# Four last images of an attention and mixture-of-experts kernel: a pair of buffers each, x1 added in place, stores by halves

## The diff under test

The whole of `arena_a` is now four pairs of buffers for the rows of `expert_out`, one pair for each of the last four images. All eight loads are issued one after the other, each pair with a semaphore of its own. The sum of an image with x1 is written over x1 in `x1_all` where there was a separate output buffer. Each image of the last four is stored in two halves of 512 columns, each as soon as it is added. The loads, sums and stores of the first 12 images are as before.

```diff
--- before.py
+++ after.py
@@ -119,8 +119,7 @@
         arena_a = sb("arena_a", [P, PRING * HALF])
         probs = arena_a[:, :].rearrange("p (u t) -> p u t", u=PRING)
         w1_all = arena_a[:, :].rearrange("p (e h) -> p e h", e=E)
-        late_y = arena_a[:, 0:4 * T].rearrange("p (s k j d) -> p s k j d", s=2, k=2, j=TB)
-        late_o = arena_a[:, 4 * T:6 * T].rearrange("p (s t) -> p s t", s=2)
+        late_y = arena_a[:, :].rearrange("p (s k j d) -> p s k j d", s=B - EARLY, k=2, j=TB)
 
 
         arena_b = sb("arena_b", [P, 2 * G * LAYERS * T], F32R)
@@ -231,14 +230,14 @@
 
         def y_of(b, k):
             if b >= EARLY:
-                return late_y[:, b % 2, k]
+                return late_y[:, b - EARLY, k]
             if b % 2 == 0:
                 return (tok, xt)[k][:, :, :]
             return v_rows if k == 0 else flat_rows[:, 0:T].rearrange("p (j d) -> p j d", j=TB)
 
         def o_of(b):
             if b >= EARLY:
-                return late_o[:, b % 2, :]
+                return x1_all[:, b, :]
             return res[:, :] if b % 2 == 0 else flat_rows[:, T:2 * T]
 
         def ps_y(b, half):
@@ -321,6 +320,7 @@
         y_scaled = sem("y_scaled")
         y_stored = [sem(f"y_stored{s}") for s in range(WR)]
         y_loaded = [sem(f"y_loaded{s}") for s in range(2)]
+        late_loaded = [sem(f"late_loaded{s}") for s in range(B - EARLY)]
         y_summed = sem("y_summed")
         yt_psum = sem("yt_psum")
         out_ready = sem("out_ready")
@@ -467,10 +467,12 @@
                 sp.dma_start(blk_in[:, s, :], sorted_rows[bass.ds(row, P), :]).then_inc(blk_loaded[s], 16)
 
             def load_y(b):
-                wait(sp, yt_psum, 2 * (b - 1) if b < EARLY else 2 * (b - 1) if b > EARLY + 1 else 0)
+                if b < EARLY:
+                    wait(sp, yt_psum, 2 * (b - 1))
                 for k in range(2):
                     sp.dma_start(y_of(b, k), expert_out[k * B * T + b * T:k * B * T + (b + 1) * T, :].rearrange(
-                        "(j p) d -> p j d", p=P)).then_inc(y_loaded[b % 2], 16)
+                        "(j p) d -> p j d", p=P)).then_inc(
+                            y_loaded[b % 2] if b < EARLY else late_loaded[b - EARLY], 16)
 
             def store_out(b):
                 wait(sp, out_ready, 2 * (b + 1))
@@ -501,11 +503,13 @@
                 sp.wait_ge(y_stored[s], 16 * (BLOCKS // WR))
             for b in range(EARLY, B):
                 load_y(b)
-                if b > EARLY:
-                    store_out(b - 1)
-            store_out(B - 1)
+            for b in range(EARLY, B):
+                for half in range(2):
+                    cols = slice(half * HALF, (half + 1) * HALF)
+                    sp.wait_ge(out_ready, 2 * b + half + 1)
+                    sp.dma_start(out_v[b, :, cols], o_of(b)[:, cols]).then_inc(out_stored[b % 2], 16)
             for s in range(2):
-                sp.wait_ge(out_stored[s], 16 * (B // 2))
+                sp.wait_ge(out_stored[s], 16 * (B // 2) + 16 * (B - EARLY) // 2)
 
 
         @block.gpsimd
@@ -1321,12 +1325,16 @@
                 nc.vector.tensor_copy(blk_dest[:, s % WR:s % WR + 1], blk_in[:, s, C:C + 1].bitcast(I32)).then_inc(dest_copied, 1)
 
             def sum_y(b):
-                wait(dve, y_loaded[b % 2], 32 * (b // 2 + 1))
+                if b < EARLY:
+                    wait(dve, y_loaded[b % 2], 32 * (b // 2 + 1))
+                else:
+                    dve.wait_ge(late_loaded[b - EARLY], 32)
                 nc.vector.tensor_tensor(out=y_of(b, 0), in0=y_of(b, 0), in1=y_of(b, 1),
                                         op=ALU.add).then_inc(y_summed, 1)
 
             def add_x1(b, half):
-                wait(dve, out_stored[b % 2], 16 * (b // 2))
+                if b < EARLY:
+                    wait(dve, out_stored[b % 2], 16 * (b // 2))
                 wait(dve, yt_psum, 2 * b + half + 1)
                 cols = slice(half * HALF, (half + 1) * HALF)
                 nc.vector.tensor_tensor(out=o_of(b)[:, cols], in0=ps_y(b, half), in1=x1_all[:, b, cols],
```

## What the kernel has to compute

```python
x = x + conv_ref(_ln_c(x), Wq, Wk, Wv, Wproj, bproj)      # attention, 8 heads of 16, over 1024 positions
t = _to_tokens(x)                                         # (16, 1024, 128)
t = t + ffn_ref(_ln_t(t), w_gating, w1, w2)               # two experts of 16 per token
x = _from_tokens(t, x)
# ffn_ref:
dispatch, combine, loss = top2_gating(x, w_gating)        # at most 256 tokens an expert and image
hidden = relu(einsum('ebcd,edh->ebch', einsum('bnd,bnec->ebcd', x, dispatch), w1))
output = einsum('ebcd,bnec->bnd', einsum('ebch,ehd->ebcd', hidden, w2), combine)
```

## Baseline

| what | value |
|---|---|
| time, median of 3 runs | 2387.88 us (2384.68 to 2392.95) |
| profiled execution, its own time | 2377.1 us |
| profiled execution, span | 2375.2 us, 49241 instructions |
| granted TensorE clock, mean | 0.975 |
| TensorE matmul busy | 2119.9 us (89%) |
| VectorE busy | 1846.1 us (78%) |
| ScalarE busy | 1542.5 us (65%) |
| GpSimd busy | 1041.2 us (44%) |
| mean DMA traffic over the span | 72 GB/s |

### One profiled run, no edit

How to read it: one execution, slowest core, us unless ns; L and a number is a source line. 1 busy time by engine, 2 the same in 40 slices (tenths; PEclk the granted TensorE clock), 3 DMA queues, 4 the chain that set the end, 5 groups by cost and what they waited for, 6 DMA issues and landing times. The chain is left out here.

```text
span 2375.2 us, 49241 instructions
## 1 busy us (share of the span) xinstructions
PE 2119.9 (89%) x14610; PEld 1161.0 (49%) x14610; DVE 1846.1 (78%) x4351; ACT 1542.5 (65%) x3153; POOL 1041.2 (44%) x1630
## 2 busy tenths in 40 slices
PE   6999999898999999899999999999846999999994
PEld 3333333333333333333333333333326999999994
DVE  6898989989998999999899998999733554445573
ACT  1677777767677777767777777777723665556551
POOL 3204544443444445344444434444344555555542
PEclk9999999999999999999999999999968999999997
DMA  4223323132323323232332313223052222222684
GB/s 121 46 41 59 62 49 72 35 66 48 64 57 57 68 41 68 41 63 53 65 62 49 70 36 65 54 53 63 17 181 72 70 70 67 67 70 70 177 248 133
DMA packets 134693, 170.57 MB, mean 72 GB/s; under 512 B 31118, under 2 KB 101140, under 8 KB 134450
## 3 DMA queue, kind: packets, MB, share of 16 engines
q1 hardware_dynamic: 117618, 134.24, 26.4%
q0 software_dynamic: 16896, 34.12, 4.1%
HBM read 64.86 MB, written 48.86 MB: 48 GB/s over the span
## 5 line engine op out<-in xcount | busy, mean ns | idle before, releaser
L952 DVE TENSOR_REDUCE sb_m_red<-banks 128x1 f32<-128x512 f32 x2048 | 1325.9, 678 | 152.4 <-PE banks L1415 144.1
L795 ACT ACTIVATE sb_arena_a<-banks 128x512 f32<-128x512 f32 x2048 | 1115.3, 599 | 446.4 <-PE banks L1439 406.8
L1415 PE MATMUL banks<-sb_arena_b 62*128 62x512 f32 x2048 | 814.4, 467 | 105.1 <-DVE sb_m_red L952 91.2
L1439 PE MATMUL banks<-sb_arena_b 64*128 64x512 f32 x2048 | 806.4, 462 | 10.7 <-ACT sb_arena_a L795 5.7
L1415 PEld LDWEIGHTS banks<-sb_arena_b 62*128 62x128 f32 x2048 | 346.9, 187 | 769.8 <-DVE sb_m_red L952 637.3
L1456 PE MATMUL banks<-sb_arena_a,sb_arena_d 128*32 128x512 f32 x4096 | 550.7, 610 | 10.0 <-ACT sb_arena_a L795 4.2
L732 POOL DMA_INDIRECT sorted_rows<-sb_rows,sb_place x256 | 251.2, 981 | 341.3 <-PE banks L1439 306.2
L778 POOL DMA_INDIRECT expert_out<-sb_arena_d x272 | 274.2, 1008 | 268.5 <-DVE sb_arena_d L1321 178.6
L1439 PEld LDWEIGHTS banks<-sb_arena_b 64*128 64x128 f32 x2048 | 337.8, 185 | 32.0 <-ACT sb_arena_a L795 24.6
L1584 PE MATMUL banks<-sb_arena_d,sb_arena_c 128*128 128x128 f32 x2176 | 289.4, 276 | 1.3 <-ACT sb_arena_d L908 1.3
L1593 PE MATMUL banks<-sb_arena_c 128*128 128x128 f32 x2176 | 287.9, 275 | 2.6 <-ACT sb_arena_c L915 1.7
(11 more groups left out here) (185 smaller groups left out, 1617.3 us busy)
## 6 DMA issues: line engine op xcount, KB each, us to landing
sb_arena_b<-sb_arena_c SPq DMA_DIRECT2D x768, 64.0 KB, 2.3
sb_arena_d<-sorted_rows SPq DMA_DIRECT2D x272, 66.0 KB
sb_x_in<-in_x_dram SPq DMA_DIRECT2D x16, 512.0 KB, 3.8
sb_res<-in_x_dram SPq DMA_DIRECT2D x16, 512.0 KB, 3.6
sb_x_all<-sb_res SPq DMA_DIRECT2D x16, 512.0 KB, 3.1
expert_out<-sb_arena_d POOLq DMA_INDIRECT x272
sorted_rows<-sb_rows,sb_place POOLq DMA_INDIRECT x256
sb_arena_a<-in_L_ffn_w_dram SPq DMA_DIRECT2D x1, 4096.0 KB, 14.0
```

The source lines that it names most:

```text
L795: nc.scalar.activation(probs[:, u % PRING, :], ps_score[:, u % RING, :], ACT.Exp, scale=SCALE).then_inc(exp_done, 1)
L952: nc.vector.tensor_reduce(out=m_red[:, s % 2, at:at + 1], in_=ps_max[:, m % SLOTS % RING, :], axis=AX.X, op=ALU.max).then_inc(max_taken, 1)
L1415: nc.tensor.matmul(ps_max[:, m % SLOTS % RING, :], qs[rows_of, g, l, half * HALF + t * P:half * HALF + (t + 1) * P], ks[rows_of, g, l, kh ...
L1439: nc.tensor.matmul(ps_score[:, u % RING, :], ks[rows_of, g, l, i * P:(i + 1) * P], qs[rows_of, g, l, half * HALF:(half + 1) * HALF], start ...
```

## Measured

The kernel needs nearly the same time, 0.35% less.

The changed kernel takes 2378.73 us (median of 12 executions, 2367.54 to 2380.94), against 2389.56 us (median of 12, 2379.12 to 2393.91) for the kernel before, on the same chip. The ratio is 0.9965 with a 95% interval of 0.9949 to 0.9982: 0.35% faster, about 8.4 us, with 4 to 12 us inside the interval. The two medians by themselves lie 10.8 us apart, which is inside it too. The forecast was 2377 us and a gain of 11 us.

What follows compares the result with a forecast made beforehand. The load queue, at about 290 GB/s, was to become the limit at the end: fourth pair at 2356.2, ready at 2360.2, last store 3, end at 2363.2, 12 us earlier. Taking 11 us off 2387.9 gave 2377 us, range 2371 to 2384.

Steps and rivals of the forecast that it cites:

- The loads of the last two images are issued only after transposes have freed a buffer: End of the kernel before: these loads wait for transposes, each costing a fresh trip of 6 us while TensorE and VectorE wait.
- The pairs come 3.46 us apart when all loads are in flight: Last four images: with eight loads sent at once, pairs stay 3.46 us apart, the fourth landing at 2356.2 instead of 2368.03.
- A tail of 23.3 us from the first load's issue (2339.91 to 2363.2): End of the kernel: last image ready at 2360.2, last store about 3 us, so the end at 2363.2, 12 us earlier.
- The queue takes back 1 to 3 us, as stores wait behind the loads: End of the kernel: stores of images 12 to 14 waiting behind loads, and shorter packets, may give back 1 to 3 us.
- The bound that reckoned all twelve transfers at 290 GB/s: End of the kernel: twelve transfers, 6.3 MB at 290 GB/s, fill 21.7 us from 2341.6, to 2363.3.
- Stores by halves: a shorter last store: Very end: the last store takes 3.1 us to the end; with half the bytes, about 3.
- In all 11 us: Whole kernel: gain of 11 us off 2387.9, from an end 12 us earlier; chance 0.81 of faster by over 0.3%.
- the term of 1 us: End of the kernel: allowance for queued stores and shorter packets, lowering the expected gain from 12 to 11 us.
- The way to a slower kernel, mixed traffic below 160 GB/s,: End of the kernel: reads, writes and short packets on one queue fall to 160 GB/s, about 2394 us; chance of slower 0.02.

## Review

### Why the prediction was right, and where its terms were off

The main cause of the gain is that the loads of images 14 and 15 are issued together with those of images 12 and 13, and no longer one round after the other. With all of the change but this early issue the kernel took 2379.03 us against 2377.37 us for the kernel before, a ratio of 1.0006 (0.9990 to 1.0021); the whole change measured 0.9965, 0.9963 and 0.9957 in three comparisons.

- **The loads of the last two images are issued only after transposes have freed a buffer.** This step named the wrong wait. In the kernel before, the transposes that free the two buffers ended at 2349.26 and 2352.56 us, and the loads were issued at 2352.15 and 2361.53 us, 2.9 and 9.0 us later. Each went out directly behind the store of an earlier image, which SyncE issues ahead of it and which waits for the additions of that image; on VectorE these stand behind the sum of the next image, and so behind the landing of its load. The forecast did not suffer, because it took the landings as they were measured, and the change takes away both waits. But it hides a cheaper change: both loads ahead of the stores, with the two old sets of buffers. By an estimate from the same trace, with the loads issued at 2349.3 and 2352.6 us, 5.9 us to the first sum and 3.5 us to the next, the last sum would start at about 2358.7 us instead of 2368.05, which would be some 9 of the 12 us. No run tried it.
- **The pairs come 3.46 us apart when all loads are in flight.** Right. In the kernel before, the sums of the last two images started 9.37 us apart; in two of three profiles of the changed kernel all pairs are 3.5 to 3.6 us apart, in the third 3.6, 5.1 and 3.2 us. (The 3.46 us would be 303 GB/s for 1.05 MB; the 3.6 us agree with the 290 GB/s of the windows.) For the two images that is 2 x (9.4 - 3.5), about 11.7 us, nearly the whole gain of the tail. What went are two fresh trips of a load (6.0 us from issue to landing, of which 1.05 MB at 290 GB/s make 3.6) and the sums, additions and stores that stood between the trips. The Trainium skill's page "DMA: Bandwidth & Descriptors", section "Anatomy of one DMA — SWDGE (gpsimd) path", puts a fixed cost of about 2.0 us on each transfer, whatever its size, for the path it describes; 6.0 less 3.6 leaves 2.4 us here, on SyncE's loads, and part of this is a store of 0.52 MB that went out just ahead of them: the first pair, with no store ahead, landed 5.5 us after the issue of its second load, which leaves 1.9.
- **A tail of 23.3 us from the first load's issue (2339.91 to 2363.2).** Right: 35.3 us before, and 23.2, 23.2 and 24.4 us in three profiles of the changed kernel. In the longest of these the third pair landed 5.1 us after the second instead of 3.6, though the loads ran at 290 to 294 GB/s until 2368 us, 1.2 us before it. Its trace alone has a packet of an instruction queue among the loads, at 2365 us, 1.2 us of one DMA engine; in the other two profiles no such packet comes after the tail has begun. It may have held up one engine's part of that pair; no run tests this, and the cause stays open.
- **The queue takes back 1 to 3 us, as stores wait behind the loads.** The waiting is real, the loss in the tail is not. The stores went out behind the loads, at up to 382 GB/s over 2 us where the loads ran at 290, and the DMA share fell to 0.56 while the last image was transposed. The bound that reckoned all twelve transfers at 290 GB/s was too pessimistic for the stores. At the very end the compute of the last image sets the time, not the traffic.
- **Stores by halves: a shorter last store.** Right in kind, and of little weight. From the last addition to the end it was 3.1 us before and 2.5 to 2.6 us in the changed kernel. With each image stored whole and all loads early, the ratios were 0.9948 (0.9925 to 0.9971) and 0.9953 (0.9939 to 0.9967), not apart from those with halves, and the tail was 23.7 to 23.8 us, about 0.6 us longer. The forecast took almost nothing for it (3.1 us down to 3).
- **In all 11 us.** The sum gave 12 us for the tail, and 1 us was taken off for the queue. The tail gained 12.1 us in two profiles and 10.9 in the third, so in the tail the term of 1 us has no counterpart but the late third pair. The times gained less: the ratios times the time before give 8.4, 8.8 and 10.2 us, with 4 to 12 us inside the first interval, and the medians lie 10.8, 8.6 and 11.0 us apart. What stands ahead of the tail scatters by more than that: the changed kernel's three profiles, from three comparisons, began the tail at 2354.5, 2344.5 and 2339.4 us, and its twelve timed executions in the first comparison lie up to 13.4 us apart. Whether a part of the 2 us that are missing has a steady cause is open; there is only one profile of the kernel before to compare with. The forecast of the time, 2377 us, was 1.7 us under the measured 2378.73, about as much as the median of the kernel before came out above its first three executions (2389.56 against 2387.88 us). That it came so near is in part luck, with such a scatter.
- **The way to a slower kernel, mixed traffic below 160 GB/s,** did not occur. The forecast leaned on a store and a pair of loads of the kernel before that landed within 6.5 us; counted from the store's issue it is 6.9 us, 228 GB/s, which is still far above 160. Sharing the issue of the loads between two engines didn't raise the rate either: 290 GB/s and a fourth pair landed 16.6 us after the first issue, against 16.7. The Trainium skill's "Trainium Kernel Development and Optimization", section "Key Constraints", says that transfers issued from several engines run on the same 16 DMA engines and that this saves only the issue time of the sequencer (the part of an engine that issues); the trace agrees, with 6.8 us of issue instead of 11.3 and the same landing.

### What to carry to other kernels

When a stage ends in a few rounds of load, compute and store that take turns in two buffers, read how far apart the loads land when they are in flight together and how far when they wait: here 3.5 and 9.4 us, and the difference times the number of waiting rounds was the gain. Then read what each load was really behind: when its buffer became free, and what the issuing engine did just before it. Here the buffers were free 2.9 and 9.0 us before the loads went out, and a store ahead of them in the program held them. Memory that an earlier stage has left free made it possible to issue all loads first, but the order of issue alone might have brought most of it. A gain of half a per cent in a kernel whose earlier part scatters by as much must be read from the stage itself, counted from an event that all traces have, and not from two spans.

### What the runs showed of the hardware that was not expected

- Loads and stores that follow each other on one queue run at different rates: the loads of 512-byte rows at 290 GB/s and a DMA share of 1.20, the stores of rows of 2 KB at about 360 to 420 GB/s in slices of 0.6 us in which they were under way throughout, and 382 GB/s in the window of 2 us shown, which holds the last of the loads as well. Direction and row length changed together, so which of them matters was not tried.
- Issue is held back by the transfers that are under way: the first two of eight loads were issued in 0.38 and 0.58 us, the others in 1.2 to 2.0 us each in four of five profiles with all eight loads sent at once by one engine (in the fifth the eighth took 3.3 us), about what one load takes at 290 GB/s.
- The granted TensorE clock was 0.50 in the tail, the 1.2 GHz level. In the kernel before, TensorE idled from 2336 to 2347 us; the clock was 1.00 up to 2340 us and 0.50 from 2342 us on, and it stayed there through the transposes of all four images. Eight transposes took 1.97 us there and 1.04 us at full clock among the blocks. One such group stands in the chain at the end, before and after alike.
